# Relation scores: zero-padding the short-contraction matmuls to 128 weight rows

### What is the reference?

```python
delta_t = (timestamps[dst] - edge_time) / (jnp.abs(time_coeff) + 1e-09)
time_mask = jax.nn.sigmoid(delta_t)[:, None]
rel_emb = rel_table[edge_type] * time_mask          # 64 relation types
src_emb = x[src]
weight_input = jnp.concatenate([src_emb, rel_emb, time_mask], axis=-1)
h = jax.nn.relu(weight_input @ W1 + b1)
dynamic_weights = jax.nn.sigmoid(h @ W2 + b2)
message = src_emb * rel_emb * dynamic_weights
q = (x[dst] @ Wq + bq).reshape(-1, NUM_HEADS, HEAD_DIM)
k = (message @ Wk + bk).reshape(-1, NUM_HEADS, HEAD_DIM)
v = (message @ Wv + bv).reshape(-1, NUM_HEADS, HEAD_DIM)
scores = (q * k).sum(-1) / HEAD_DIM ** 0.5
```

### What was edited?

The relation matmul with the low pieces reads all 128 rows of the one-hot matrix and all 128 rows of `rel_lo`, of which rows 64 to 127 are now zero. The tiles of the key bias pieces and of the ones beside them get 128 rows instead of 3, rows 3 to 127 of the bias pieces being zero. Two memsets on VectorE are added in the preparation at the kernel's start, and one copy there shrinks to 64 rows. The number of matmuls and their columns stay as they were.

```diff
-        bkp = sb(top, "bkp", [3, GT * D], BF16)
-        ones3 = sb(top, "ones3", [3, P], BF16)
+        bkp = sb(top, "bkp", [P, GT * D], BF16)
+        ones3 = sb(top, "ones3", [P, P], BF16)
...
                     v.memset(ones3[:, :], 1.0)
+                    v.memset(bkp[:, :], 0.0)
...
-                    link(v.tensor_copy(rel_lo[:, :], relR[:, :]))
+                    v.memset(rel_lo[TYPES:P, :], 0.0)
+                    link(v.tensor_copy(rel_lo[0:TYPES, :], relR[0:TYPES, :]))
...
                                 w = oh[:, s, GE + t * P:GE + (t + 1) * P]
                                 mm(ps_r[h][:, t, :], w, rel_hm[:, :], start=True, stop=False)
-                                m = mm(ps_r[h][:, t, :], oh[0:TYPES, s, GE + t * P:GE + (t + 1) * P], rel_lo[0:TYPES, :], start=False, stop=True)
+                                m = mm(ps_r[h][:, t, :], w, rel_lo[:, :], start=False, stop=True)
```

### Where does the old version spend its time?

One profiled execution on the slowest core, in us unless ns is written; L12 is line 12 of the kernel. 1 busy time (PEld: TensorE's weight loads), 2 busy tenths in 40 slices (PEclk: granted clock), 3 DMA queues, 4 the chain that ended last, 5 costly groups with the idle time before them and its releaser, 6 DMA issues. The chain is left out here.

```text
span 6002.3 us, 106930 instructions
## 1 busy us (share of the span) xinstructions
PE 3702.0 (62%) x29332; PEld 3072.6 (51%) x29332; DVE 3608.1 (60%) x10985; ACT 1536.9 (26%) x3920; POOL 4158.9 (69%) x4416
## 2 busy tenths in 40 slices
PE   4666265566354444455565699999985864445556
PEld 2555255455354334444555477777764753344444
DVE  4499377599574235444454688888878952223335
ACT  0377001377200011000000455555550140000004
POOL 6677677377677756777777577777776447777772
PEclk8655599655596555555555799999997985555557
DMA  5588477488585445667772466666653621111111
GB/s 164 162 242 241 132 243 245 130 242 242 157 249 178 152 126 134 165 174 180 188 201 64 129 207 207 206 207 206 207 155 111 205 86 53 53 53 53 53 53 37
DMA packets 564740, 944.43 MB, mean 157 GB/s; under 512 B 122022, under 2 KB 226111, under 8 KB 563599
## 3 DMA queue, kind: packets, MB, share of 16 engines
q1 hardware_dynamic: 263779, 403.40, 20.6%
q0 software_dynamic: 140576, 316.92, 20.5%
q10 hardware_dynamic: 159840, 217.27, 12.6%
HBM read 703.64 MB, written 235.53 MB: 156 GB/s over the span
## 5 line engine op out<-in xcount | busy, mean ns | idle before, releaser
L256 POOL DMA_INDIRECT s_rows<-rel_tab,src_v x832 | 809.8, 973 | 272.5 <-issue 224.8
L256 POOL DMA_INDIRECT stash<-gat_tab,src_g x784 | 780.5, 995 | 253.2 <-issue 219.8
L256 POOL DMA_INDIRECT gcn_rows<-gcn_tab,src_g x784 | 748.6, 955 | 249.5 <-issue 229.1
L256 POOL DMA_INDIRECT ggn_rows<-ggn_tab,src_g x784 | 742.9, 948 | 248.3 <-issue 248.3
L256 POOL DMA_INDIRECT stash<-in_x,src_g x736 | 730.1, 992 | 248.4 <-issue 203.1
L1612 PE MATMUL e_psb<-tmp,e_oh 128*128 x3328 | 540.8, 323 | 547.5 <-DVE e_oh L1583 459.5
L2128 PE MATMUL gcn_pso<-gcn_rows,gcn_oh 128*128 x1952 | 504.9, 440 | 477.1 <-SPq L967 386.4
L1612 PEld LDWEIGHTS e_psb<-tmp,e_oh 128*128 128x128 f32 x3328 | 484.0, 226 | 604.6 <-issue 604.4
L1958 PE MATMUL ggn_pso<-ggn_rows,ggn_oh 128*128 x1952 | 484.7, 428 | 473.0 <-SPq L967 466.1
L1958 PEld LDWEIGHTS ggn_pso<-ggn_rows,ggn_oh 128*128 128x128 f32 x1952 | 418.2, 316 | 540.1 <-issue 540.1
L2128 PEld LDWEIGHTS gcn_pso<-gcn_rows,gcn_oh 128*128 128x128 f32 x1952 | 434.5, 327 | 503.8 <-issue 503.8
(11 more groups left out here) (503 smaller groups left out, 8106.2 us busy)
## 6 DMA issues: line engine op xcount, KB each, us to landing
edge_v<-stash SPq DMA_DIRECT2D x392, 256.0 KB, 2.2
g_lo_rows<-lo_rows ACTq DMA_DIRECT2D x392, 256.0 KB
e_values<-edge_v SPq DMA_DIRECT2D x392, 256.0 KB
oh_dram<-tmp ACTq DMA_DIRECT2D x208, 256.0 KB
s_oh<-oh_dram SPq DMA_DIRECT2D x208, 256.0 KB
edge_v<-acc SPq DMA_DIRECT2D x208, 256.0 KB, 3.0
r_values<-edge_v SPq DMA_DIRECT2D x208, 256.0 KB, 2.9
tmp<-drel_rows ACTq DMA_DIRECT2D x208, 128.0 KB
```

Source lines behind the costliest of these rows:

```text
L256: pool.indirect_dma_start(rows[:, t, :], None, tab[:, :], bass.IndirectOffsetOnAxis(ap=edges[:, t:t + 1], axis=0)).then_inc(s_land, 16)
```

### How long did it take before?

| | before |
|---|---|
| median of 3 runs | 6004.02 us (5998.45 to 6004.09) |
| profiled execution, its own time | 6004.1 us |
| its span in the trace | 6002.3 us |
| PE / PE weight loads busy | 62% / 51% |
| DVE / ACT / POOL busy | 60% / 26% / 69% |
| relation gathers (POOL, 832) | 809.8 us busy, 973 ns each |
| mean granted TensorE clock | 0.694 of full speed |

### Faster or slower?

Run time stayed within half a per cent, up by 0.4%.

The changed kernel takes 6023.13 us (median of 8 runs, 6020.67 to 6025.74), against 5998.69 us for the kernel before in 8 runs (5994.39 to 6004.09): a ratio of 1.004, with a 95% interval of 1.0029 to 1.0051. It is slower by 24 us.

A forecast was written before the change was run, and what follows sets the result against it. TensorE's 5.10 us step was taken to bound the 208-step scores stage, with GpSimd next at 5.00 us; some 200 x 0.10 = 20 us gained, or only a few us, gave 5988 us, range 5978 to 6004 us.

The forecast's parts named there:

- TensorE's gain: Scores stage: equal weight rows save 8 x 0.10 = 0.8 us, perhaps 0.2 us around the bias; TensorE's step about 4.1 us.
- GpSimd right behind: Scores stage: four gathers at 0.95 + 0.30 = 1.25 us make GpSimd's step 5.00 us, so little of TensorE's saving counts.
- The two branches of the sum: Extra 0.10 us in one gather of four: slack from TensorE's pace (somewhat likelier), or GpSimd's own cost.
- the 0.10 us vanishes: Scores stage: the extra gather time is TensorE's slack; step falls to 5.00-5.02 us, gaining some 200 x 0.10 = 20 us.
- the 0.10 us stays: Scores stage: the extra gather time is GpSimd's own cost; the step stays and a few us come at the ends.
- The way to slower that was named: Scores stage: waiting TensorE's clock drops to half in parts, steps pass 5.1 us, 6030 us in all; slower by over 0.2%: 0.05.

### Why was the prediction wrong?

**The main cause.** The kernel became 24 us slower because a faster TensorE handed the pace of the scores stage to GpSimd's gathers, and these are then held up by VectorE. With TensorE as the limit, VectorE's operations on the hidden layer started at a point set by TensorE, and cost one gather of nearly each step 0.1 us: 102 gathers met the addition of the gathered rows, 92 one of the four products behind it. With GpSimd as the limit, the addition starts when rows land, which mostly is just before the start of another gather: in 126 steps it began 0.05 to 0.40 us ahead, in place of 5. That gather then stands still until the 0.69 us addition ends: 126 gathers over 1.10 us in place of 5, and 1085.6 us from the first of the 832 gathers to the last in place of 1062.6, which is 23 us. Shown by an experiment: with the addition's second input taken from PSUM and nothing else changed (so that the gathered rows are left out of the gate, but still waited for), the changed kernel took 5982 us in place of 6023, and its longest gather 1067 ns in place of 1463.

**TensorE's gain: right.** The prediction said that alternating 128 and 64 weight rows left some 0.10 us, about a weight load, exposed at every relation matmul, and that padding would take TensorE's step from 5.1 to about 4.1 us. The pair of relation matmuls fell from 0.43 to 0.22 us, and in the middle of the stage TensorE is busy for 120 of 150 us where it was busy for all 150; 120.5 / 150 of a 5.22 us step is 4.2 us. The key bias was put at perhaps 0.2 us; padded alone it gave about 0.3 us. The Trainium skill, "TensorEngine Tiling (Array Packing)", section Key Properties, says that a change of the tiling mode drains TensorE, and 128 and 64 rows are different modes in that page's list. By that rule the load could not hide; the trace agrees in the cost, with 0.21 us per 256-column matmul against 0.11 us once the rows are equal, but does not show a drain as such.

**GpSimd right behind: right.** The prediction took 4 x 1.25 = 5.00 us as GpSimd's own step and gave 20 us as the gain if the 0.10 us in one gather of four was slack that would vanish. With no large VectorE operation left that has both inputs in SBUF, the step was 5.00 us and the time 5976 us against 5998: 22 us gained. The reasoning on where the limit would go was sound; the kernel as changed did not get there.

**The step that failed: a gather was priced as a constant.** The two branches of the sum were "the 0.10 us vanishes" and "the 0.10 us stays"; neither let it grow. It grew to 0.22 us per step: the changed kernel's gathers start 1.306 us apart (1085.6 / 831), so its step is 4 x 1.306 = 5.22 us, against 5.00 with no hold. The prediction had one gather of 1.05 us before it and never asked what VectorE did then. The trace of the kernel before has it. That gather, at 4300.88 us, met the first of the four products, with its start just ahead:

```profile
4300.82 0.29 DVE L2488 SCALAR_TENSOR_TENSOR s_hm<-s_hm,w_w 128x128 f32<-128x128 f32 x1
```

Others met the addition, which at 3906.11 us began 0.45 us before a gather's start and ended 0.24 us after it. A product holds a gather for 0.1 us at most; the addition, with its start just ahead of the gather's, for up to 0.5 us. The prediction did not ask where the addition would go once something else released it, and the change of the releaser moved it there.

**The way to slower that was named did not happen.** It was a falling TensorE clock. The granted clock stayed at 1.00 in the middle of the stage (2.4 GHz), with TensorE busy for 80% of it.

**Other explanations that the runs rule out.** The padded matmuls do not cost in themselves: with twelve more of them in each step the changed kernel got faster, 6006 us, since TensorE was nearly the limit again. The preparation's memsets do not explain it: the 23 us lie between the first gather and the last, and the first came 2.2 us earlier than before. Collisions of transfers do not explain it: taking one input of a VectorE operation from PSUM left every transfer and its order as they were and took 42 us off the stage. With the key bias alone padded, one of the five padded matmuls of a step, TensorE's step fell to 4.82 us and the kernel already lost about 11 us of the 24 (ratio 1.0018, 1.0009 to 1.0028). A fifth of the loss would be 5 us, at the edge of that interval, so this run alone does not settle whether the loss goes with the amount of padding; the run with twelve more padded matmuls does.

**How the hold reads in the skill.** The Trainium skill, "SBUF — State Buffer", section Who interferes with whom, says that a VectorE instruction with two SBUF inputs contends with a GpSimd instruction that reads SBUF, because its second input comes through a shared read interface, and calls the shared pair of ports an exclusive lock. The gathers read their row indices from an SBUF tile. The trace agrees: every one of the 102 gathers of the kernel before that met the addition ended 0.81 to 0.83 us after it. The same section infers that such an addition leaves the making of a transfer's descriptors alone; here the gather as a whole is held, 1.46 us at worst in place of 0.95, and no run shows which part of it.

**What stays open.** That it is the reading of the indices which is held, and not another access of the gather, was not isolated. In the kernel before, one gather per step was held for just the slack that GpSimd had against TensorE (5.11 less 5.00 us); with the addition's input in PSUM the time stayed at 5998 us and holds of the same length went on, 170 of them, all beside VectorE's products. That GpSimd always runs into the next hold until its slack is used up fits this, but was not tried with all the holds away.

### What carries over to other kernels?

When two engines have nearly the same step time, speeding up one does not only uncover the other: it also changes who releases the third, and so the phase at which operations meet. Before predicting that "the next limit is X per step", look at what runs beside the slower instances of the next limit's instruction, and ask whether that neighbour will now be released by the limit itself. If GpSimd's gathers set the pace, keep VectorE operations with both inputs in SBUF short beside them, or give them one input from PSUM: here that was worth 41 us, in a kernel that for this test left the gathered rows out of the gate.

### What did the runs show of the hardware?

- A gather of 128 rows on GpSimd takes 0.95 us. If a VectorE `tensor_tensor` (128x512, float32, 0.69 us) with both inputs in SBUF began over 0.04 us before the gather and still runs 0.13 us after its start, the gather ends 0.81 to 0.83 us after that operation, up to 1.46 us in all. One that begins later leaves the gather at 0.95 us (22 cases). The same operation with one input in PSUM takes the same 0.69 us, and none of the 135 gathers that began beside it passed 0.96 us.
- Four `scalar_tensor_tensor` (128x128, 0.29 us each) with both tensors in SBUF account for the gathers of up to 1.07 us that are left then; with one input of these in PSUM too, the longest of 832 gathers took 0.98 us.
- Matmuls of 256 bf16 columns at the full clock start 0.11 us apart if all have 128 weight rows, and 0.21 us apart if 128 and 64 rows alternate. One matmul with 3 weight rows among others with 128 cost TensorE about 0.3 us per step (5.11 us, and 4.82 us with it padded).
